# Adaptive conditioning and a gated FFN on one core: four units of W by slices in the head, the last steps of the down product by bank, and one merged low-part product

## What was changed

Three parts.

1. The head of the first half. Units 0 to 3 are loaded, rounded and multiplied side by side: each load brings a slice (two of the eight k tiles) of all four units, and TensorE takes chunk c of `x` with slice c of the four units (in the order 1, 2, 0, 3) before chunk c + 1, into four PSUM banks. Unit 4 follows in a fifth bank (bank 4), and only then are the adapter's `B` and `lh` waited for and the five units closed; unit 5 uses bank 0. The `lora_in` products stand later in the order than before, and loads and roundings of units 5 to 9 and of the next chunks of `x` are placed anew. Unit 3 lies in ring slot 4.
2. The end of down. The last three steps are run bank by bank, a semaphore is set for each bank, and VectorE adds a bank when it is ready; the last bank is added and stored in two halves, the second by ScalarE's queue.
3. The k tile of down with only 64 rows that mean something (`kp == PAIRS`) of operand sum `D_A12`: its weights stand in rows 0 to 63 and again in 64 to 127 (the host now gives scales for both, where it gave zeros), and the block of the inner values holds its high part in rows 0 to 63 and its low part in rows 64 to 127. High x high and high x low are then one matmul.

```diff
+AHEAD_SLOTS = (0, 1, 2, 4)
+AHEAD = len(AHEAD_SLOTS)
+SLICE = D // AHEAD
+NEXT_UNIT = ({2: 6, 4: 7, 6: 8, 7: 9}, {m: m + 2 for m in range(KT)})
+AHEAD_END = (1, 2, 0, 3)
+AFTER_BANKS = (4, 0)
+NEXT_CHUNK = ({1: 1, 3: 2, 5: 3}, {2: 0, 3: 1, 4: 2, 5: 3})
...
+BANKWISE = 3
...
+def stacked(t):
+    run, kp = STEP[t]
+    return run // HALVES == D_A12 and kp == PAIRS
...
+def cond_bank(h, u):
+    if h == 0 and AHEAD <= u < AHEAD + len(AFTER_BANKS):
+        return AFTER_BANKS[u - AHEAD]
+    return COND_BANKS[u % 4]
...
+            def load_slices(c):
+                sp.dma_start(w_raw(c).rearrange("p (u q) -> p u q", u=AHEAD),
+                             wT[0:AHEAD, :, c * SLICE:(c + 1) * SLICE].rearrange("u p q -> p u q"))\
+                    .then_inc(w_in[w_stage(c)], 16)
...
-            load_w(0, 0)
+            load_slices(0)
             adapters = [None, None]
             for h in range(HALVES):
                 if h == 0:
                     load_x(h, 0, 1)
+                    load_slices(1)
                     adapters[0] = [sp.value_load(idx[0:1, b:b + 1], min_val=0, max_val=SLOTS - 1) for b in range(4)]
                     load_a(h, 0)
                     load_x(h, 0, 2)
+                    load_slices(2)
                     load_x(h, 0, 3)
-                    load_w(h, 1)
-                    load_w(h, 2)
+                    load_slices(3)
+                    load_w(h, 4)
+                    sp.wait_ge(u_lo, 3)
+                    load_w(h, 5)
                     load_b(h, 0)
                 else:
                     sp.wait_ge(joined, HALVES * PAIRS * 2 + 2)
                     sp.wait_ge(hf_done, event(0, PAIRS, 3))
-                load_w(h, 3)
-                load_w(h, 4)
-                if h > 0:
+                    load_w(h, 3)
+                    load_w(h, 4)
                     inner_stored(0, KP)
                     sp.wait_ge(h_sum, KP * 4)
                 load_x(h, 1, 0)
-                sp.wait_ge(u_lo, unit(h, 0, 2) + 1)
-                load_w(h, 5)
+                if h > 0:
+                    sp.wait_ge(u_lo, unit(h, 0, 2) + 1)
+                    load_w(h, 5)
                 load_x(h, 1, 1)
                 if h > 0:
                     sp.wait_ge(b_lo, h * 2 * 2 + 2)
                 load_w(h, 6)
                 sp.wait_ge(a_lo, h * 2 + 1)
                 load_a(h, 1)
+                sp.wait_ge(u_lo, unit(h, 0, 4) + 1)
...
+                cols = slice(0, NT) if m < 3 else slice(0, BT)
                 sp.wait_ge(evicted, 7 * 4 + m + 1)
                 q = (mh * 4 + m) * NT
-                sp.dma_start(out[h * 2 + n, :, q:q + NT], outgo[:, m, :]).then_inc(end_out[m], 16)
-            for m in range(4):
+                sp.dma_start(out[h * 2 + n, :, q:q + NT][:, cols], outgo[:, m, cols]).then_inc(end_out[m], 16)
+            for m in range(5):
...
+            def round_slices(c):
+                act.wait_ge(w_in[w_stage(c)], 16)
+                (some, one), (raw_some, raw_one) = slices(0, c), raw_slices(c)
+                act.activation(some, raw_some, ACT.Copy)
+                copy(one, raw_one, u_hi)
             def round_unit(h, u):
                 act.wait_ge(w_in[w_stage(u)], w_landed(h, u))
-                if u >= UNIT_SLOTS:
+                if h == 0 and u < AHEAD + len(AFTER_BANKS):
+                    act.wait_ge(ahead_mm, AHEAD_END.index(u % UNIT_SLOTS) + 1)
+                elif u >= UNIT_SLOTS:
                     act.wait_ge(c_mm, h * HALF_UNITS + u - UNIT_SLOTS + 1)
-                elif h > 0:
+                else:
...
+                rows = slice(0, LASTM if stacked(t) else P)
+                copy(k_part(t, 0)[rows, :], land[rows, t % LAND, :], k_hi)
...
+            for c in range(AHEAD):
+                round_x(0, 0, c)
+                round_slices(c)
+                if c == 1:
+                    round_a(0, 0)
             for h in range(HALVES):
                 evac_lora(h, 0)
+                if h == 0:
+                    round_unit(0, AHEAD)
+                    round_b(0, 0)
+                    round_unit(0, AHEAD + 1)
+                    round_x(0, 1, 0)
                 act.wait_ge(bias_in, 16)
                 for m in range(KT):
-                    round_unit(h, m + 2)
+                    if m in NEXT_UNIT[h]:
+                        round_unit(h, NEXT_UNIT[h][m])
                     evac(h, 0, m)
-                    if m in (2, 3, 4, 5):
-                        round_x(h, 1, m - 2)
+                    if m in NEXT_CHUNK[h]:
+                        round_x(h, 1, NEXT_CHUNK[h][m])
...
+            (mh, n), h = outcome(7)
+            act.wait_ge(evicted, 8 * 4 + 1)
+            q = (mh * 4 + 3) * NT + BT
+            act.dma_start(out[h * 2 + n, :, q:q + BT], outgo[:, 3, BT:NT]).then_inc(end_out[4], 16)
...
+                if stacked(t):
+                    low(k_part(t, 0)[LASTM:P, :], land[0:LASTM, t % LAND, :], k_part(t, 0)[0:LASTM, :], k_lo)
+                else:
+                    low(k_part(t, 1), land[:, t % LAND, :], k_part(t, 0), k_lo)
...
-                evict(7, m)
+                dve.wait_ge(xr_in, 8 * 16)
+                dve.wait_ge(end_mm, m + 1)
+                for b in range(1 if m < 3 else 2):
+                    cols = slice(0, NT) if m < 3 else slice(b * BT, (b + 1) * BT)
+                    dve.tensor_tensor(outgo[:, m, cols], outgo[:, m, cols], ps[:, DOWN_BANKS[1][m], cols], ALU.add)\
+                        .then_inc(evicted, 1)
 
...
-                    u = n * KT
-                    unit_may_start(h, u)
-                    if n == 0 and h > 0:
-                        pe.wait_ge(e_copied, h * (PAIRS * 2 + 1))
-                    elif n > 0:
-                        pe.wait_ge(lh_lo, (h * 2 + n) * 2)
-                    for c in range(4):
-                        pe.wait_ge(x_lo, h * 8 + n * 4 + c + 1)
-                        unit_chunk(u, n, c)
-                        if c == 0:
-                            pe.wait_ge(a_lo, h * 2 + n + 1)
-                        i = lora_in(n, c)
-                    i.then_inc(lora_mm, 1)
-                    unit_may_start(h, u + 1)
-                    for c in range(4):
-                        unit_chunk(u + 1, n, c)
-                    pe.wait_ge(b_lo, h * 2 + n + 1)
+                    u, side = n * KT, 2
+                    if h == 0 and n == 0:
+                        for c in range(4):
+                            pe.wait_ge(x_lo, c + 1)
+                            if c == 3:
+                                lora_in(0, 3).then_inc(lora_mm, 1)
+                            pe.wait_ge(u_lo, c + 1)
+                            for m in AHEAD_END:
+                                i = unit_chunk(0, m, 0, c)
+                                if c == 3:
+                                    i.then_inc(ahead_mm, 1)
+                            if c == 1:
+                                pe.wait_ge(a_lo, 1)
+                                lora_in(0, 0)
+                            elif c == 2:
+                                lora_in(0, 1)
+                                lora_in(0, 2)
+                        side = AHEAD + 1
+                        unit_may_start(0, AHEAD)
+                        for c in range(4):
+                            unit_chunk(0, AHEAD, 0, c)
+                        pe.wait_ge(b_lo, 2)
+                    else:
+                        unit_may_start(h, u)
+                        if n == 0:
+                            pe.wait_ge(e_copied, h * (PAIRS * 2 + 1))
+                        else:
+                            pe.wait_ge(lh_lo, (h * 2 + n) * 2)
+                        for c in range(4):
+                            pe.wait_ge(x_lo, h * 8 + n * 4 + c + 1)
+                            unit_chunk(h, u, n, c)
+                            if c == 0:
+                                pe.wait_ge(a_lo, h * 2 + n + 1)
+                            i = lora_in(n, c)
+                        i.then_inc(lora_mm, 1)
+                        unit_may_start(h, u + 1)
+                        for c in range(4):
+                            unit_chunk(h, u + 1, n, c)
+                        pe.wait_ge(b_lo, (h * 2 + n + 1) * 2)
                     pe.wait_ge(lh_lo, (h * 2 + n + 1) * 2)
-                    lora_out(u, n).then_inc(c_mm, 1)
-                    lora_out(u + 1, n).then_inc(c_mm, 1)
-                    for m in range(2, KT):
+                    for m in range(side):
+                        lora_out(h, u + m, n).then_inc(c_mm, 1)
+                    for m in range(side, KT):
...
+            def down_step(t, m, first, last_one):
+                run, kp = STEP[t]
+                o, h = divmod(run, HALVES)
+                wh, wl = (wd_part(o * KP + kp, part)[:, m * P:(m + 1) * P] for part in range(2))
+                th, tl = (k_part(t, part) for part in range(2))
+                bank = ps[:, DOWN_BANKS[h][m], :]
```

(114 more changed lines are left out.)

## The computation

```python
base = einsum('bti,oi->bto', x, W) + b
lora = einsum('btr,bro->bto', einsum('bti,bir->btr', x, A[idx]), B[idx])
c = base + lora * 2.0
# dequantize: w = (code - zero) * scale, two codes in one int, groups of 64
g = einsum('bsh,ih->bsi', c, Wg)          # inter = 2752
u = einsum('bsh,ih->bsi', c, Wu)
h = silu(g) * u
out = x + einsum('bsi,hi->bsh', h, Wd)
```

## Where the time went without the edit

| | before |
|---|---|
| time, median of 3 runs | 1469.83 us (1469.45 to 1471.25) |
| the profiled execution: its own time, and its span | 1469.82 us, 1468.0 us |
| PE busy | 1450.3 us (99%), 6454 matmuls |
| weight loads (PEld) | 1201.6 us (82%) |
| DVE busy | 1111.2 us (76%) |
| ACT busy | 537.1 us (37%) |
| mean granted TensorE clock | 0.995 |
| chain that ended last | PE 97%, DMA 1%, SP queue 1% |

### Its profile

The page is one execution under the profiler, slowest core; times in us unless marked ns, Lnnn a source line. Parts: engine busy times, 40 slices in busy tenths (PEclk is TensorE's granted clock), DMA queues, the critical chain, the costliest instruction groups (busy, mean ns, idle before and its releaser), DMA issues.

```text
span 1468.0 us, 16990 instructions
## 1 busy us (share of the span) xinstructions
PE 1450.3 (99%) x6454; PEld 1201.6 (82%) x6454; DVE 1111.2 (76%) x1333; ACT 537.1 (37%) x789; POOL 1.4 (0%) x6
## 2 busy tenths in 40 slices
PE   6999999999999999999999999999999999999998
PEld 5888888888888888888888888888888888888886
DVE  2678999888888557799988888887888964455542
ACT  3435333333333344353333333332333343434321
POOL 0000000000000000000000000000000000000000
PEclk8999999999999999999999999999999999999999
DMA  6721222222222447302322222233574553335553
GB/s 176 204 83 33 79 79 95 86 93 94 94 93 94 160 150 221 101 1 87 106 94 88 79 81 84 93 130 109 186 250 146 173 172 95 100 94 160 177 185 115
DMA packets 74945, 174.00 MB, mean 119 GB/s; under 512 B 8464, under 2 KB 9488, under 8 KB 73840
## 3 DMA queue, kind: packets, MB, share of 16 engines
q1 hardware_dynamic: 50672, 125.20, 27.9%
q10 hardware_dynamic: 24192, 47.72, 8.9%
HBM read 124.13 MB, written 48.76 MB: 118 GB/s over the span
## 4 chain that ended last, share of the span: by engine, by line
PE 97%; DMA 1%; SPq 1%; ACT 0%; issue 0%; DVE 0%; DVEq 0%
PE ps L1543 19%; PE ps L1544 19%; PE ps L1545 19%; PE ps L1669 10%; PE ps L1670 10%; PE ps L1668 10%; PE ps L1515 4%; PE ps L1516 4%; PE ps L1517 4%; DMA t2f<-loraB 1%; SPq L463 1%; PE ps L1522 0%; PE ps L1506 0%; PE ps L1507 0%; ACT Wr L611 0%
## 5 line engine op out<-in xcount | busy, mean ns | idle before, releaser
L1543 PE MATMUL ps<-T,Wr 128*128 128x512 f32 x1208 | 469.9, 389 | 0.0
L1544 PE MATMUL ps<-T,Wr 128*128 128x512 f32 x1208 | 469.9, 389 | 0.0
L1545 PE MATMUL ps<-T,Wr 128*128 128x512 f32 x1208 | 469.9, 389 | 0.0
L1545 PEld LDWEIGHTS ps<-T,Wr 128*128 128x128 f32 x1208 | 226.8, 188 | 47.1
L1543 PEld LDWEIGHTS ps<-T,Wr 128*128 128x128 f32 x1208 | 226.8, 188 | 46.9
L1544 PEld LDWEIGHTS ps<-T,Wr 128*128 128x128 f32 x1208 | 226.8, 188 | 46.9
L611 ACT ACTIVATE Wr<-buf 128x1024 fp32r<-128x1024 f32 (+1 forms) x157 | 159.3, 1020 | 221.8 <-PE ps L1545 170.0
L1668 PE MATMUL ps<-Wr,T 128*128 128x512 f32 x616 | 239.6, 389 | 0.0
L1669 PE MATMUL ps<-Wr,T 128*128 128x512 f32 x616 | 239.6, 389 | 0.0
L1670 PE MATMUL ps<-Wr,T 128*128 128x512 f32 x616 | 239.6, 389 | 0.0
L981 DVE TENSOR_TENSOR Wr<-land,Wr 128x512 fp32r<-128x512 f32 x154 | 106.0, 690 | 144.2 <-ACT Wr L611 144.0
(11 more groups left out here) (106 smaller groups left out, 1207.2 us busy)
## 6 DMA issues: line engine op xcount, KB each, us to landing
land<-hsp SPq DMA_DIRECT2D x154, 256.0 KB, 2.8
raw<-guq SPq DMA_DIRECT2D x44, 512.0 KB, 4.0
hsp<-t2f ACTq DMA_DIRECT2D x88, 256.0 KB, 3.1
hsp<-zz ACTq DMA_DIRECT2D x66, 256.0 KB, 2.7
sz<-gusz SPq DMA_DIRECT2D x44, 256.0 KB, 4.4
zz<-wT SPq DMA_DIRECT2D x18, 512.0 KB, 5.4
outgo<-xT SPq DMA_DIRECT2D x8, 1024.0 KB, 5.1
outT<-outgo ACTq DMA_DIRECT2D x14, 512.0 KB, 3.8
```

What stands on the lines that cost most here:

```text
L1543: pe.matmul(o, wh, th, start=(first and k == 0), stop=False, skip_group_check=True)
L1544: pe.matmul(o, wh, tl, start=False, stop=False, skip_group_check=True)
L1545: i = pe.matmul(o, wl, th, start=False, stop=(k == MB - 1), skip_group_check=True)
```

## Measured

Faster: a run takes 0.71% less time than it did.

| | before | after |
|---|---|---|
| time | 1469.93 us (1469.45 to 1471.25, 4 runs) | 1459.82 us (1459.32 to 1460.52, 4 runs) |
| ratio | | 0.9929, 95% interval 0.9914 to 0.9943 |
| the profiled execution: time, span | 1469.82 us, 1468.0 us | 1460.09 us, 1458.3 us |
| PE matmuls, busy | 6454, 1450.3 us | 6446, 1447.1 us |
| mean granted clock | 0.995 | 0.998 |

The kernel is 10.1 us faster, 0.7%. The forecast was 1455.0 us with 1450.5 to 1461.0 as its range: the way is right, and the gain is two thirds of the 15 us foreseen.

The account below looks back on a forecast made before the run. TensorE was taken to bound the kernel: head -12.5, down -1.8 and end about -1.5 us sum to -15.8, rounded down to -15, giving 1455.0 us, 8 in 10 between 1450.5 and 1461.0.

Parts of the forecast that it names:

- The surplus of the head: From the first unit to unit 5: 47.8 us less 32.2 us of work leaves 15.6 us, nearly all removable; 3 us taken back.
- slower slices and a later B: In the head: first slices take two instructions each on ScalarE and VectorE, B issued some 6 us later; within the 3 us taken back.
- unit 8, which may wait about 2 us: After the head: first gate and up weights on VectorE stand closer to unit 8, which may wait about 2 us.
- The 80%: VectorE at 61 to 120 us: the first gate and up weights were said to take 80% of its time.
- matmuls at half clock: In the head, behind the waits for A (5.1 us) and B (5.7 us): counted as part of the 15.6 us surplus.
- Eight matmuls fewer: In the down product: eight matmuls fall away at 0.23 us each, -1.8 us.
- the end by bank: After the last matmul: of four additions (2.48 us) only one, in two halves, is left, about -1.5 us.
- the last store is shorter: At the kernel's end: the last store was said to be shorter, with no size given.
- The sum: Whole kernel: head -12.5, down -1.8, end about -1.5 us make -15.8 us, rounded down to -15.
- The other side: In the head: B held up past 50 us, VectorE late for gate and up; costs about 20 us, 1474 us; slower 0.01.

## Looking back

### Why the prediction was right in its direction and a third too high

The main cause of the measured 10.1 us is the head: with the two parts in the down product alone the kernel took 1466.75 us, 3.0 us less than before, which leaves some 7 us for the head. Four units of W side by side give TensorE three more units of work for the times in which it had stood still for the adapter's A (5.1 us) and B (5.7 us), and it no longer falls to half clock there: unit 5 starts 13.3 us earlier (43.44 us, before 56.77 us). More than half of that is given back at once, at unit 8, the first unit of the second round. Its load of W is not ready: TensorE stops 4.93 us and runs the next 5.25 us at half clock, 7.4 us in all, so 5.7 us of the head's gain are left when gate and up begin. With that one load put ahead of the load of B for the second round (the second B), the kernel took 1454.2 us in place of 1459.8 us, the stop fell to 1.70 us and the clock stayed full.

- **The surplus of the head.** The prediction took the time from the first unit to unit 5 (47.8 us) less the work in it (32.2 us) and called 15.6 us removable; it took 3 us back, two of them for unit 8 and so one for slower slices and a later B. By unit 5 that is 14.6 us; the measured gain was 13.3 us. The mechanism was right and the size near. The slices and B cost 2.3 us and not 1: 0.4 us by a later first matmul, 1.1 us of waiting at the third chunk, 0.4 us for B, which landed at 38.65 us, and some 0.3 us that the traces do not single out.
- **The step that was off: "unit 8, which may wait about 2 us", because VectorE's gate and up weights stand closer to it.** The place was right, cause and size were not. The stop was 4.93 us because the load of W ran behind the second B's 1 MB on the same queue: 14.4 us to land behind it, 7.6 us ahead of it. The 1.70 us that remain with the load ahead are VectorE's, and they are near the 2 us foreseen. The 80% that the prediction read are all of VectorE's work from 61 to 120 us; of the weights, two sets of 3.1 us each stood in front of unit 8. With unit 8's low part moved ahead of the second set on VectorE, the time stayed at 1459.65 us. And the stop's second price, 2.5 us at half clock, was not in the sum at all, though the same sum had counted "matmuls at half clock" behind the old waits as a gain. With the stop filled by 22 matmuls whose result nobody reads, the clock held at 1.00 and the kernel took 1458.49 us.
- **How it could have been read beforehand.** In the kernel before, a load of W issued right ahead of the first B (14.56 us) took 7.6 us to land, and the two issued right behind it (from 16.69 us) took 17.0 us. Unit 8's load, behind the second B, landed at 70.1 us, 14.1 us after its issue, and its low part was done 1.4 us before TensorE asked for it: that was all the slack it had. The change moved TensorE forward there by 13.3 us and the load's issue by 7.2 us, which only the trace after tells; 13.3 - 7.2 - 1.4 = 4.7 us, and the transfer took 0.3 us longer, so 5.0 us. By starts the stop is 65.70 - 60.60 = 5.1 us (the profile counts 4.93 us of it as idle). The prediction followed the first B through the queue and not the second.
- **The down product.** Eight matmuls fewer at 0.23 us were put at 1.8 us, and the end by bank at 1.5 us; "the last store is shorter" had no price. The way from the last matmul to the end went from 5.73 to 3.57 us, 2.2 us. These two parts alone on the old head measured 1466.75 us, 3.0 us less, with an interval from 1.8 to 5.1 us that holds the 4.0 us of the traces; the split between the two is read from the traces, not run.
- **The sum.** Before it was rounded to 15 us it was 15.8 us, with 2 us for unit 8. The kernel with the load ahead waits 1.7 us there, and it is 15.5 us faster than before. That this agrees so well is in part luck: the head fell 1.3 us short of the sum and the end went 0.7 us beyond it.
- **The other side.** The prediction feared that the first B would be held up past 50 us (1474 us). It landed at 38.65 us, 14.8 us after its second half was issued, and five units of work covered nearly all of it. It was issued 7.8 us later than before (22.91 us, before 15.09 us), not some 6 us, at a cost of 0.4 us.

Of the clock the traces show: after the stop of 4.93 us it was 0.50 of full, after one of 1.70 us it stayed at 1.00. The Trainium skill's page "TensorE: Matmul & The Clock Gate", section "What's actually happening", says that a gate halves the clock of an idle array and opens once it has been busy; the trace agrees, and the run with the filled stop is the clean case, since only the idleness was taken away (from unit 8 to gate and up it took 49.5 us in place of 51.9 us).

Of the queue the traces show 14.4 us against 7.6 us for the same 512 KB by whether the second B stands ahead. The Trainium skill's page "DMA: Bandwidth & Descriptors", section "Queues, rings and completion order", says that each DMA engine takes the descriptors of one issuer's ring in order; the pair of runs agrees. Why B itself is slow (14.8 us for the first round's 1 MB, 16.2 us in the kernel before, both from the issue of its second half) was not tried. The same page, in "Rules for kernel authors", says that a transfer whose outermost dimension is a broadcast of fewer than 16 copies uses at most that many of the engines. B's has 8. No run here shows whether that is the reason.

### What to carry to other kernels

When a change lets the bounding engine run ahead, go through every load that it needs in the next rounds and write down the slack that each had: forward shift of the engine, less forward shift of the load's issue, less old slack is about the new stop (here 13.3 - 7.2 - 1.4 = 4.7 us, where 4.93 us were measured). It holds as long as the load takes as long as before. Put a load that is needed soon ahead of a larger slow one on the same queue, even where the order did no harm before. Count a stop of TensorE of this length with the half clock behind it: 4.9 us of waiting cost 7.4 us, and a stop of 1.7 us cost nothing beyond itself.

### What the runs showed of the hardware that was not expected

A load of 512 KB of W took 14.1 and 14.4 us to land right behind the 1 MB of the second B, and 17.0 us behind the first B of the kernel before; right ahead of B it took 7.6 us in both places. The transfers of the kernel before say so for the first B (the load at 14.56 us, ahead of it, and the two from 16.69 us, behind it; KB each, median us to landing):

```profile
wx<-wT SPq DMA_DIRECT2D x1, 512.0 KB, 7.6
...
zz<-wT SPq DMA_DIRECT2D x2, 512.0 KB, 17.0
```

The queue was not idle meanwhile: from 43.44 to 60.77 us in the kernel after, the engines moved 237 GB/s. And the time at which the clock comes back differs from run to run of the same head: in the profiled execution with the old head and the new end the granted clock was 0.55 from 38.4 to 45 us where the kernel before had 0.82, and the first gate and up matmul came 1.95 us later.
